# Retention block with routed experts on one core: first token tile alone through the head, gating of the third tile on VectorE, six gathers in a row, overflow expert numbers loaded ahead, routed rows added tile by tile

### What is the reference?

```python
xn = layernorm(x)                                    # no scale, no shift
# attention with decay: 16 heads of 16
q, k, v = (xn @ w.T for w in (wq, wk, wv))
scores = (q @ k.T) * 16**-0.5 * gamma_h ** (i - j)   # i >= j, no softmax
y = layernorm(scores @ v) * ln_w + ln_b
attn = (y * silu(xn @ wg.T)) @ wo.T
# 32 experts, four for each token, 192 hidden features
logits = xn @ router_w.T + router_b
top_vals, top_idx = top_k(logits, 4)
rw = softmax(top_vals) * 1.8
routed = sum_k rw_k * down[e_k] @ (silu(gate[e_k] @ xn) * (up[e_k] @ xn))
shared = (silu(xn @ sg.T) * (xn @ su.T)) @ sd.T
out = x + attn + routed + shared
```

### What was edited?

The head works on tile 0, tile 1 and then pairs, and TensorE does the scores of tile 0 before the projection of tile 1; normalising tiles 2 to 7 moves behind the first decayed scores. Tile 2 of the attention (`CPB - 2`) is gated by VectorE, five of the 32 comparisons of positions go to GpSimd, `code_blocks` is cut in two. GpSimd issues gathers 0 to 5 together ahead of `output_scale`. The expert numbers are found before the last decayed scores of tile 6. Tiles 5 to 7 of the output move to later places. The last overflow block starts a step earlier and the last pair writes to other banks. In the tail VectorE adds routed rows tile by tile between the steps of the shared expert, and takes two rows of tile 5 from TensorE.

```diff
+HEAD = ((0,), (1,), (2, 3), (4, 5), (6, 7))
-O_BASE = (4, 7, 10, 13)
+O_BASE = (4, 7, 10, 12)
+POOL_HOT = range(5, 10)
+DVE_ROWS = {n: (0, 1, 2, 3) for n in range(5)} | {5: (2, 3)}
+PE_ROWS = ((5, 0), (5, 1), (6, 0), (6, 1), (6, 2), (6, 3), (7, 0), (7, 1), (7, 2), (7, 3))
-WARM_UP = 20
+WARM_UP = 17
...
 # sync: the register loads of the overflow experts stand ahead of the waits
             for j in range(STATIC_O):
-                need(sp, od_ps, j)
-                overflow_in(SUBS * j, wo_in[j])
+                experts = overflow_experts(SUBS * j)
...
+                overflow_in(experts, wo_in[j])
...
 # scalar
+                if t == T_RANK + 1:
+                    hot_positions(t, "y")
-                if t >= 1:
+                if 1 <= t < T_EXPERT:
                     normalise_output(t - 1)
...
             gate_unit(0)
+            normalise_output(NT - 3)
             take_outputs(NT - 1)
...
 # gpsimd
+            def hot_positions():
+                pool.wait_ge(pos_sb, 1)
+                pool.wait_ge(pool_cst, 1)
+                for a in POOL_HOT:
+                    nc.gpsimd.tensor_scalar(pos_hot[:, a, :], iota_bf[:, :], pos_f[:, a:a + 1], None, ALU.subtract
+                                            ).then_inc(pool_hot_sb, 1)
...
                 if t == T_INVERT:
-                    gather(0)
-                    gather(1)
+                    for k in range(4):
+                        gather(k)
                 if t == T_INVERT + 1:
-                    gather(4)
-                    gather(5)
                     gather(6)
                 if (t + 1) % CPB > 0:
                     decay_queries(t + 1)
+                if t == T_INVERT:
+                    gather(4)
+                    gather(5)
+                    spread_values(t + 1)
                 if t >= 1:
                     output_scale(t - 1)
-                if t == T_INVERT:
-                    gather(2)
-                    gather(3)
...
+                if t == T_RANK + 1:
+                    hot_positions()
-                if 1 <= t < NT - 2:
+                if 1 <= t < NT - 2 and t != CPB - 1:
                     gate_output(t - 1)
...
+            for w in range(YRING):
+                pool.wait_ge(sent[w], 16 * SENT[w])
             later_rounds(pool, later)
...
 # vector
                         make_codes()
+                        find_block_experts()
                     decay_scores(t, r)
+                    if t == 0 and r == 0:
+                        refine(2, slice(2, NT))
+                        for u in range(2, 6):
+                            normalise(u)
+                if t == 0:
+                    normalise(6)
+                    normalise(7)
...
                 if t == T_RANK + 2:
+                    gate_output(CPB - 2)
                     dve.wait_ge(pos_sb, 1)
                     one_hot_blocks()
-                    code_blocks()
                 if t >= 1:
                     output_moments(t - 1)
+                if t == T_RANK + 2:
+                    code_blocks(0)
...
                 if t == T_RANK + 3:
+                    code_blocks(1)
                     code_rows()
-                    weigh_choices()
...
+                if s == PAIRS - 1:
+                    results(s - 1)
                 if s < PAIRS:
                     multiply_unit(2 * s + 1)
...
             add_sums(0)
             add_sums(1)
+            add_routed(0, 0)
+            add_routed(0, 1)
+            add_routed(0, 2)
             shared_hidden(2)
+            add_routed(0, 3)
+            add_routed(1, 0)
             add_sums(2)
+            add_routed(1, 1)
             add_sums(3)
-            add_routed(DVE_PARTS[0])
+            add_routed(1, 2)
             shared_hidden(3)
-            add_routed(DVE_PARTS[1])
+            add_routed(2, 0)
...
 # tensor
+                if s == PAIRS - 1:
+                    down(s - 1)
                 if s < PAIRS:
                     gate_up(2 * s + 1)
                 if s == 0:
-                    project_out(NT - 3)
+                    transpose_back(NT - 3)
+                if s == 1:
+                    project_out(NT - 2)
...
+                if s == PAIRS:
+                    down_one(s - 1, 0)
+                    down_one(s - 1, 1)
...
             project_qk(0)
+            transpose_tokens(1)
             pe.wait_ge(wvg_in, 16)
             project_vg(0)
+            pe.wait_ge(xnT_sb, 2)
+            scores(0)
             project_qk(1)
             for t in range(NT):
                 more = t + 1 < NT
-                scores(t)
+                if t >= 1:
+                    scores(t)
+                if t == 1:
+                    router_logits()
```

More of the change, by code:

```diff
@@ L302, in build @@
         ident = cst[:, C_ID:C_ID + P]
-        x_in = [sem(f"x_in{i}") for i in range(NT // 2)]
+        x_in = [sem(f"x_in{i}") for i in range(len(HEAD))]
         c_in = sem("c_in")
@@ L451, in tokens_in @@
             def tokens_in(u):
-                s = slice(2 * u, 2 * u + 2)
+                s = slice(HEAD[u][0], HEAD[u][-1] + 1)
                 sp.dma_start(x_sb[:, s, :], x_v[:, s, :]).then_inc(x_in[u], 16)
             tokens_in(0)
+            tokens_in(1)
             sp.dma_start(wqkvg[:, :, 0:2 * D], w_qkvg[:, :, 0:2 * D]).then_inc(wqk_in, 16)
             sp.dma_start(wqkvg[:, :, 2 * D:4 * D], w_qkvg[:, :, 2 * D:4 * D]).then_inc(wvg_in, 16)
-            for u in range(1, NT // 2):
+            for u in range(2, len(HEAD)):
                 tokens_in(u)
@@ L475, in pairs_in, with overflow_experts, overflow_in @@
                 sp.dma_start(w_mem[:, p * PW:(p + n) * PW], w_exp[:, p * PW:(p + n) * PW]).then_inc(we_in[p + n - 1], 16)
-            def overflow_in(first, signal):
-                for j in range(SUBS):
-                    e = sp.value_load(eid_row[0:1, bass.ds(first + j, 1)], min_val=0, max_val=E - 1)
+            def overflow_experts(first):
+                return [sp.value_load(eid_row[0:1, bass.ds(first + j, 1)], min_val=0, max_val=E - 1) for j in range(SUBS)]
+            def overflow_in(experts, signal):
+                for j, e in enumerate(experts):
                     sp.dma_start(o_mem[I2:P, j * OW + XW:(j + 1) * OW], w_ovf2[bass.ds(e * I2, I2), :]).then_inc(signal, 16)
@@ L528, in _ @@
                 else:
-                    sp.wait_ge(tot_sb[t], sum(n == t for pair in DVE_PARTS for n, _, _ in pair))
+                    sp.wait_ge(tot_sb[t], 1)
                 sp.dma_start(out_v[:, t, :], x_sb[:, t, :]).then_inc(out_done, 16)
@@ L558, in take_logits_transposed @@
                 nc.scalar.copy(lgT[:, :], ps_vg[:, 0:2 * P]).then_inc(lgT_sb, 1)
+            act_hot = [a for a in range(NA) if a not in POOL_HOT]
             hot = [0]
@@ L653, in expert_step @@
                     take_overflow_hidden().then_inc(oht_sb, 1)
-                if s in O_BASE:
+                if s in O_BASE and s - 2 not in O_BASE:
                     take_overflow_tokens(O_BASE.index(s))
@@ L658, in expert_step @@
                     gate_unit(2 * s + 1)
-                if s == 0:
-                    normalise_output(NT - 1)
+                if s in O_BASE and s - 2 in O_BASE:
+                    take_overflow_tokens(O_BASE.index(s))
                 copies(s, 1)
@@ L722, in shared_gate, with diagonals @@
                 nc.scalar.activation(silSC[0:I2, :], ps_sc[i % 2][I2:P, 0:2 * P], ACT.Silu).then_inc(ssil_sb, 1)
[L724 to L728, removed]
+            def diagonals(n):
+                for i, (m, k) in enumerate(PE_ROWS):
+                    if m == n:
+                        a = n * TOPK + k
+                        nc.scalar.activation(diag[:, i, :], ident, ACT.Copy, scale=rw[:, a:a + 1]).then_inc(diag_sb, 1)
             act.wait_ge(dn_ps, 2 * PAIRS)
@@ L882, in moments @@
             def moments(t):
-                if t % 2 == 0:
-                    dve.wait_ge(x_in[t // 2], 16)
+                u = [tiles[0] for tiles in HEAD].index(t) if t in [tiles[0] for tiles in HEAD] else None
+                if u is not None:
+                    dve.wait_ge(x_in[u], 16)
                 return nc.vector.bn_stats(stats[:, t, :], x_sb[:, t, :])
@@ L1143, in expert_step @@
                     multiply_overflow(oh_sb)
-                if s >= 1:
+                if 1 <= s and s != PAIRS - 1:
                     results(s - 1)
@@ L1235, in shared_hidden, with add_routed @@
                                             ).then_inc(sh_sb, 1)
+            done = {}
             def add_sums(n):
                 dve.wait_ge(sdn_ps, n + 1)
+                if n in done:
+                    dve.wait_ge(dve_step, done[n])
                 nc.vector.tensor_tensor(x_sb[:, n, :], x_sb[:, n, :], ps_sd[n // 2 % 2][n % 2][:, 0:D], ALU.add).then_inc(sadd_sb, 1)
[L1241 to L1251, removed]
-                        ins = nc.vector.scalar_tensor_tensor(x_sb[:, n, lo:hi], back[:, n, k, lo:hi], rw[:, a:a + 1],
```

(65 more changed lines are left out.)

180 lines of the change are left out of this document (104 added, 76 removed).

### What did one profiled run look like?

How to read it: one execution, slowest core, us unless ns; L and a number is a source line. 1 busy time by engine, 2 the same in 40 slices (tenths; PEclk the granted TensorE clock), 3 DMA queues, 4 the chain that set the end, 5 groups by cost and what they waited for, 6 DMA issues and landing times.

```text
span 211.4 us, 4591 instructions
## 1 busy us (share of the span) xinstructions
PE 196.6 (93%) x1601; PEld 145.6 (69%) x1601; DVE 114.8 (54%) x355; ACT 97.2 (46%) x247; POOL 111.7 (53%) x153
## 2 busy tenths in 40 slices
PE   8998998999289998978999999999999999899985
PEld 2675755777057685768888776866877877487663
DVE  2368589798917693865433343343243334333994
ACT  2155246643759623344334944934753682134400
POOL 0333037624943757777777577777777733450000
PEclk9999999999959999999999999999999999999999
DMA  5986999992000007999984634333533352136993
GB/s 161 277 350 203 366 415 427 450 448 111 0 5 0 3 0 223 394 380 342 372 302 139 211 98 119 123 97 103 147 104 100 113 185 95 57 101 202 348 332 111
DMA packets 18535, 42.36 MB, mean 200 GB/s; under 512 B 2501, under 2 KB 11082, under 8 KB 17744
## 3 DMA queue, kind: packets, MB, share of 16 engines
q1 hardware_dynamic: 14624, 33.03, 43.0%
q0 software_dynamic: 3456, 8.92, 12.9%
q10 hardware_dynamic: 432, 0.12, 0.3%
HBM read 34.71 MB, written 7.86 MB: 201 GB/s over the span
## 4 chain that ended last, share of the span: by engine, by line
PE 63%; DVE 15%; POOL 7%; DMA 7%; issue 4%; ACT 2%; SPq 1%; POOLq 0%; DVEq 0%
PE bank L1490 19%; PE bank L1503 7%; PE bank L1507 5%; DVE w_mem L1055 4%; PE bank L1666 4%; PE bank L1468 4%; DMA x_sb<-x_dram 4%; DMA xg_mem<-xn_rows,codes 3%; PE bank L1456 3%; PE bank L1430 3%; PE bank L1516 3%; PE bank L1694 3%; PE bank L1382 2%; PE bank L1367 2%; POOL xg_mem L781 1%
## 5 line engine op out<-in xcount | busy, mean ns | idle before, releaser
L1490 PE MATMUL bank<-xb_mem,w_mem 128*128 128x128 f32 x384 | 47.7, 276 | 0.1
L789 POOL DMA_INDIRECT y_rows<-y_mem,codes x36 | 36.3, 1008 | 20.7 <-DVE y_mem L1116 12.0
L1490 PEld LDWEIGHTS bank<-xb_mem,w_mem 128*128 128x128 f32 x384 | 45.2, 192 | 0.9 <-issue 0.5
L781 POOL DMA_INDIRECT xg_mem<-xn_rows,codes x36 | 35.6, 988 | 13.4 <-issue 9.7
L1108 DVE TENSOR_TENSOR h_mem<-h_mem,bank 128x128 f32<-128x128 f32 x32 | 9.2, 287 | 43.8 <-ACT h_mem L613 43.7
L1055 DVE TENSOR_TENSOR w_mem<-bank,w_mem 128x512 f32<-128x512 f32 x32 | 20.0, 683 | 3.0 <-PE bank L1382 2.9
L1116 DVE COPY y_mem<-bank 128x256 f32<-128x256 f32 x36 | 13.8, 420 | 10.9 <-PE bank L1507 10.6
L612 ACT ACTIVATE h_mem<-bank 128x128 f32<-128x128 f32 x32 | 8.9, 278 | 20.3 <-PE bank L1490 19.9
L625 ACT COPY w_mem<-w_mem 128x1024 f32 x16 | 16.2, 1042 | 4.4 <-PE bank L1534 3.6
L1503 PE MATMUL bank<-w_mem,h_mem 128*128 128x256 f32 x64 | 17.4, 394 | 0.9 <-DVE y_mem L1116 0.9
L1357 PE MATMUL bank<-w_mem 128*128 128x128 f32 x128 | 15.6, 275 | 0.0
(11 more groups left out here) (166 smaller groups left out, 323.1 us busy)
## 6 DMA issues: line engine op xcount, KB each, us to landing
w_mem<-w_exp_dram SPq DMA_DIRECT2D x3, 3456.0 KB, 20.7
w_mem<-w_late_dram SPq DMA_DIRECT2D x7, 1152.0 KB, 7.8
w_mem<-y_rows SPq DMA_DIRECT2D x8, 512.0 KB, 7.3
x_sb<-x_dram SPq DMA_DIRECT2D x4, 256.0 KB, 7.6
w_mem<-w_qkvg_dram SPq DMA_DIRECT2D x2, 512.0 KB, 6.6
w_mem<-decay_dram SPq DMA_DIRECT2D x1, 1024.0 KB, 9.6
xn_rows<-w_mem SPq DMA_DIRECT2D x2, 512.0 KB, 3.0
xnt_rows<-w_mem SPq DMA_DIRECT2D x1, 1024.0 KB, 4.3
```

Source lines behind the costliest of these rows:

```text
L781: nc.gpsimd.indirect_dma_start(xg[:, k % RING, :], None, xn_rows, bass.IndirectOffsetOnAxis(ap=codes[:, c, 0:1], axis=0),).then_inc(tok_in ...
L789: nc.gpsimd.indirect_dma_start(y_rows, bass.IndirectOffsetOnAxis(ap=codes[:, c, 1:2], axis=0), ysb[:, k % YRING, :], None, bounds_check=RO ...
L1490: last = nc.tensor.matmul(ps_gu[j][:, m * P:(m + 1) * P], w[:, o:o + P], xbT[:, p % 2, (2 * g + j) * P:(2 * g + j + 1) * P], start=(g == 0 ...
```

### How fast was the old version?

| | |
|---|---|
| device time, median of 3 runs | 211.75 us (211.63 to 212.35) |
| the profiled execution's own time | 213.28 us |
| its span | 211.4 us |
| mean granted TensorE clock | 0.983 |
| busy: TensorE / VectorE / ScalarE / GpSimd | 196.6 / 114.8 / 97.2 / 111.7 us |
| chain that ended last: TensorE / VectorE / GpSimd / DMA | 63% / 15% / 7% / 7% |

### What was expected?

TensorE, busy 93% of the span, was taken as the bound, with gains only where it idles or runs slowly. Terms 4.7 + 1.6 + 1.8 + 0.4 = 8.5 us gave 203.3 us, taken as 203.8 us; range 201.8 to 207.0 us.

### Faster or slower?

The kernel now needs 2.7% less time.

The kernel took 206.61 us (median of 4 runs, 205.50 to 207.00) against 212.05 us before (4 runs, 211.63 to 213.19): a ratio of 0.973, 95% interval 0.967 to 0.978. The forecast was 203.8 us with a range of 201.8 to 207.0 us. The profiled run is the fastest of the four (205.50 us), while the one before took 213.28 us, more than any of that kernel's four runs, so the two spans, 211.4 and 203.7 us, lie 7.7 us apart where the medians lie 5.4 us apart. What sets the fastest run apart is TensorE's clock: its mean is 1.000, the three others have 0.991 or 0.992.

What follows compares the result with a forecast made beforehand.

Steps and rivals of the forecast that it cites:

- GpSimd's gating is stretched while VectorE compares blocks: Attention tile 4: TensorE waits 3.8 us to turn tile 2 back because VectorE's block comparisons stretch GpSimd's gating.
- With the gating on VectorE the tile is ready in time; 2 us for new waits: Tile 4: VectorE gating readies tile 2 about when TensorE wants it; 2 us charged for waiting on the residual.
- 2.9 us lost to the lower clock come back: Tile 4, 8 us after the gap: clock 0.61 makes 4.5 us of work take 7.43 us; 2.9 us lost.
- 1.6 us at the first gathers: First gathers: waits of 1.4 us for rows and 0.5 us for expert numbers go; 1.6 us counted.
- 2.1 us in the tail, of which 1.8 us are kept: Tail: fewer diagonal rows and shorter waits give 2.1 us; 1.8 us kept, since rows must return sooner.
- The half of the last pair's wait: Tail: half of TensorE's 0.9 us wait at the last expert pair was to go.
- the diagonal products: Tail: two of twelve diagonal rows, 4 of 24 matmuls, leave TensorE, saving 0.9 us.
- the wait for the shared hidden values: Tail: TensorE's 0.8 us wait on the shared hidden values was to go.
- The head gives 0.4 us, because VectorE's work hardly shrinks: Head: perhaps 0.4 us, as VectorE's total work before the first weighed values hardly shrinks.
- The case for a slower kernel: Tiles 4 and 5: VectorE's list becomes the chain, gaps move, first pairs and tail stall; about 213 us, chance 0.04.

### Why was the prediction right in direction and range and 2.8 us too low?

The main cause of the gain is in tiles 3 to 5 of the attention. In the kernel before, TensorE stood still for 3.8 us until GpSimd had gated tile 2, and then ran at the lower clock for a while. From the projection of tile 3 to the products that invert the routing it took 39.8 us before and 35.3 us in the profile after, 4.5 of the 7.7 us between the two profiles: 2.0 us less idle time, and 2.5 us less for the same products at the higher clock. With the gating of tile 2 on VectorE and nothing else changed the kernel took 208.8 us against 212.5 us, ratio 0.986. The head gave the next part, 1.8 us when changed alone.

- **"GpSimd's gating is stretched while VectorE compares blocks."** Right, and shown: with the two comparisons moved away from it, GpSimd's operations took 0.63 and 0.64 us instead of 2.46 and 2.43 us, and one of tile 3 that then met a comparison took 2.63 us. Each stretched operation ended 0.5 us after the comparison that it met. The section "SBUF: two separate sides" of the Trainium skill's page "SBUF — State Buffer" describes a pair of ports that VectorE, when it reads two operands from that memory, and GpSimd hold in turn for a whole instruction. The traces agree, since GpSimd's 0.64 us stayed whole beside VectorE's decayed scores, which read one operand from PSUM.
- **"With the gating on VectorE the tile is ready in time; 2 us for new waits."** Right in size: TensorE waits 0.2 us for the gating, 0.6 us for ScalarE and 1.6 us for the residual, and its idle time in the stage fell from 5.4 to 3.4 us, 2.0 us where 3.8 - 2.0 = 1.8 us was forecast. With the gating alone the wait came back elsewhere, as 2.3 us for ScalarE, whose copy stood behind ten comparisons of positions, but the idle time was 3.5 us already. At an equal mean clock of 0.992 the stage was 36.8 us with the gating alone and 36.8 us with all of tile 4's edits. So moving five of the comparisons to GpSimd and cutting the product of block codes in two bought no time of their own, at most a clock that holds more often (8 of 13 runs against none of four).
- **"2.9 us lost to the lower clock come back."** This is one of the steps that failed, in size. At the full clock 2.5 us came back, TensorE's products in the stage taking 31.9 us instead of 34.4 us, and this in only one run of four. The three others had a mean clock of 0.991 or 0.992 and took 206.3 to 207.0 us against 205.5 us. A profile with the same tile 4 and a mean of 0.992 has the lower clock behind the 1.6 us wait for the residual: its products take 33.5 us and the stage 36.8 us instead of 35.3 us, so that only 0.9 us came back. With the residual put ahead of the block codes all six runs were at 0.998 to 1.000 and the median was 205.0 us, although TensorE then waited 1.5 us in tile 5 instead.
- **"1.6 us at the first gathers."** Right by the profiles, 1.8 us: from the products that invert the routing to the first product with an expert's down weights it took 26.0 us before and 24.2 us after. The waits for gathered rows (1.4 us) and expert numbers (0.5 us) are gone, and the small ones there are 1.1 us instead of 1.0 us. It was not tried by itself.
- **"2.1 us in the tail, of which 1.8 us are kept."** The other step that failed: nothing was kept. From the first product with an expert's down weights to the end the profiles take 111.5 us before and 111.6 us after. The half of the last pair's wait, 0.45 us, came to nothing: the wait fell from 0.9 to 0.2 us, but the pair's products run in two halves and the pair takes 2.7 us instead of 2.6 us. From the shared expert's first product on it took 26.0 us before and 25.8 us after. There the diagonal products gave 0.6 us instead of 0.9 us, and the wait for the shared hidden values 0.5 us instead of 0.8 us. Of this 0.3 us went to a wait for rows that came back, just what the prediction had allowed, and 0.4 us behind the last sum, from which it is 2.5 us to the end instead of 2.1 us. The work taken from TensorE also filled VectorE, which was busy for 7.44 of its last 7.52 us, so that by this trace faster rows alone would not have ended the kernel earlier. With the old way of adding put back the kernel took 205.4 us, and at the full clock 205.3 to 205.8 us where the new one took 205.5 us. TensorE then waited for no row at all and the tail took 26.0 us: the two ways of adding meet different limits at the same time.
- **"The head gives 0.4 us, because VectorE's work hardly shrinks."** Too small by more than 1 us: 1.8 us alone. VectorE's work did not shrink (22.5 us busy up to the projection of tile 3, 21.2 us before), but it now fills time in which VectorE waited: its first decayed scores start at 14.0 us instead of 17.8 us, ahead of the normalising. Which of the head's edits carries the gain was not tried.

Between the two profiles the parts give 1.5 us (head), 4.5 us (tiles 3 to 5), 1.8 us (gathers) and -0.1 us (the rest), 7.7 us, against 0.4, 4.7, 1.6 and 1.8 us, 8.5 us, forecast. That the sum is near is in part luck: the head was counted too small by 1.1 us and the tail too large by 1.9 us. The medians differ by only 5.4 us, because the profile after was a run at full clock, 1.1 us below its median, and the profile before a run 1.2 us above its own. The case for a slower kernel, that TensorE's gaps merely move, came true in a small part, the 1.6 us wait.

What stays open is what decides in which runs the clock falls. With all of tile 4's edits on the kernel before, TensorE has the same 1.6 us wait, and three of four runs were at 0.999 to 1.000; with the old tail in the kernel after it was four of five, in the kernel after one of four. Open, too, is why the kernel before with all of tile 4's edits took 209.8 us, ratio 0.985, no less than with the gating alone (0.986): its profile shows a stage of 35.6 us, 4.2 us shorter than before, behind a head 1.1 us later than before and 2.3 us later than with the gating alone, and whether the head was as late in its other runs is not known.

### What carries over to other kernels?

When a wait of the busiest engine is to be taken away, list what stands directly behind the late step on every engine: here the wait of 3.8 us passed to ScalarE (2.3 us) and then to VectorE (1.6 us). Split a stage into idle and busy time of the engine that does the same work in both kernels: here 2.0 us of the 4.5 us were waiting and 2.5 us the clock, and the gating alone had won nearly all of the waiting. Of two engines that slow each other down, moving the short work to the other engine was worth 3.0 us here; moving the long operation in time carried the collision to another tile and was worth 1.3 us. Work taken from one engine in a tail helps only as far as the engine that gets it has room. Compare stages between fixed places of the list, and runs at the same mean clock, before reading a cause from two profiles; one slow and one lucky profile here overstated the gain by 2.3 us.

### What did the runs show of the hardware?

- The lower clock came without a long wait. In a profile whose longest wait in tile 4 was 1.6 us, sixteen products soon after it took 3.17 us instead of 1.95 us, and the mean granted clock of the 8 us from 58 us on was 0.79; in another profile of the same list it stayed at 1.00. Runs came at means of about 1.000, 0.992 and 0.984, and the step from 1.000 to 0.992 was worth some 1.1 to 1.8 us between medians of the same kernel.
- How often the clock fell went with the waits in tile 4. With 3.8 us for GpSimd the mean was at 0.992 or below in all 30 runs of the kernel before that were timed beside the experiments and in all ten with the new head alone; with 2.3 us for ScalarE in all four; with 2.1 us for ScalarE and 1.9 us a tile later in six of ten; with 0.6 and 1.6 us in five of thirteen; with 0.6 and 0.2 us there and 1.5 us a tile later in none of six.
- A GpSimd operation of 0.64 us took 2.43 to 2.63 us when it met a VectorE comparison of 2.15 to 2.48 us with two operands in SBUF, and 0.64 us beside VectorE's decayed scores, with one operand in PSUM.
- The head ended between 32.9 and 35.2 us in four profiles of the old head, in the order in which VectorE had waited for token tiles (5.8, 6.0, 6.5 and 7.6 us). In four profiles of the new one, which starts with a single tile, it ended between 31.9 and 32.6 us.
